# Token tiles in pairs beside the attention tail, the first inner layer inside the recurrence, and layer 1's first turns between the last outer products

## The chip, the cores and the metric

The kernel runs on one core of a Trainium2 chip. The metric is the device time of one execution in microseconds (us). The core's engines run their own queues in order and wait for one another on semaphores: TensorE (PE: matmuls and transpositions into PSUM), VectorE (DVE), ScalarE (ACT), GpSimd (POOL) and SyncE (SP), which issues the DMAs.

## The reference, cut to what matters

The input is 4 batches of 2048 tokens with 256 channels, fp32.

```python
def _L0_ffn_ref(x, ...):                     # 16 heads of 16 channels
    q, k, v = heads(Wq, bq), heads(Wk, bk), heads(Wv, bv)
    q_scaled = (q / norm(q) + query_embedding) * softplus(temperature)
    h = softmax(q_scaled @ k.T / sqrt(16)) @ v
    gates = softmax(h @ Wr.T + br); sw = softmax(h @ Ws.T + bs)
    # the top 3 of 15 gates and the two shared weights give one factor per token
    return (h * masked_gates.sum(-1)) @ Wp.T + bp

def _L0_attn_ref(x, ...):
    normed = _rms(x)
    k, v, r = normed @ Wk.T, normed @ Wv.T, sigmoid(normed @ Wr.T)
    def step(state, kvt):                    # kv = k * v, over the tokens
        return ew * state + kvt, state + eu * kvt
    x = x + mixer_scale * ((r * wkv) @ Wo.T)
    h = leaky_relu(_rms(x) @ Wfc.T, 0.5)     # 256 -> 1024
    return x + mlp_scale * (h * h @ Wmlp.T)  # 1024 -> 256

x = x + 0.5 * _L0_ffn_ref(_layernorm(x), ...)
x = x + _L0_attn_ref(_layernorm(x), ...)
x = x + 0.5 * _L0_ffn_ref(_layernorm(x), ...)
```

## The kernel before

A loop over the batches (`Fori`) holds three parts on each engine: `ffn` with layer 0, `recurrence`, and `ffn` with layer 1. The tokens of a batch are 16 tiles of 128 (t) or 4 chunks of 512 (c). Each engine's queue is written out by hand; the order in the code is the order on the engine, and semaphores (`wait_ge`, `then_inc`) are all that ties the engines together.

**ffn.** A front makes queries and keys and splits them in bf16 parts. Between them, `turn_next(c)` on TensorE transposes the normalised chunk c into banks 0 and 1, and `xt_copy(c)` on ScalarE copies it out. Then come 256 steps g (16 blocks of 16). In a step TensorE computes scores in two halves (`score`, L1517), ScalarE takes their exponentials in two halves (`exp_half`, L657), and `products(g-1)` multiplies those of the step before with the values (L1550). Beside all this a ring of 1024 score tiles runs ahead (`element`, L1539); VectorE takes each one's maximum (L1020). The ring ends at step TAIL = 235.

**The tail.** The last 21 steps have no ring. Beside the first 12 of them the finished attention output is processed a token tile at a time (`t < EARLY`, EARLY = 12): `turn(t)` (four transpositions into bank 1, L1580, between the two halves of the scores), `turned(t)` on VectorE (division by the denominator, L1041 and L1043, signals `hn_ready`), `back(t)` (two transpositions into bank 2, L1596), `turned_back(t)` on ScalarE, `project(t)` (into bank 3, L1606) and `read_y(t)` on ScalarE (L680, L681, signals `y_read`). A bank is written again only after its reader has signalled. After every four tiles VectorE has the gates of a chunk: `gates_in(c)`, then ScalarE's `gates_exp(c)`, `gates(c)`, `residual(c)`. In layer 0 `seam(c)` adds statistics, `first_norm(c)` and `first_rms(c)` follow, each behind a guess of an inverse root by ScalarE (`seam_guess`, `rms_guess`). In layer 1 VectorE takes the statistics of the next batch instead. ScalarE does all that stands in `behind(step)` after the step's second exponential, and what stands in `between(step)` between the two. The last four tiles (12 to 15) are turned and projected after the last step, in pairs already.

**recurrence.** For each chunk and each half kt of the channels: `gather(c)` on TensorE computes k, v and r (`columns`, L1376, banks 2 to 7); ScalarE copies k (`gather_k`, L769) and takes the exponential of r (`gather_r`, L774), GpSimd adds 1 (L544), ScalarE guesses the inverse (`invert`). VectorE runs the state (`state(c, kt)`, L1201 to L1214, `kv_read`) and multiplies by r (`weigh`, L1225 to L1230, `rw_ready`). `mix(c)` (L1367, banks 0 and 1) is the output product, `add_mix(c)` adds it to x1, `squares(c)` and `second_norm(c)` normalise. After the fourth chunk the inner layers follow: for each chunk 8 columns of 512 tokens (L1376 with `wfc`, banks 2 to 5), a hand-over ScalarE `Relu` (L865) - VectorE addition (L1274, `fc_read`) - ScalarE `Square` (L856), and `down(c)`, the outer product (L1730, banks 6 and 7), one chunk behind. VectorE adds it to x_res with statistics (`add_out`), and `normalise` makes layer 1's input. `down(3)` is TensorE's last, then layer 1 starts with transposing chunk 0.

## Time and profile before

| | us |
|---|---|
| median of 3 runs (lowest to highest) | 7118.49 (7114.78 to 7124.27) |
| the profiled execution: time | 7123.09 |
| its span, first to last instruction | 7121.3 |
| from one batch to the next | 1767 to 1768.3 |
| layer 0's ring in batch 0, up to | 751.2 |
| layer 0's tail (21 steps) | 751.2 to 820.0 |
| recurrence and inner layers, up to the last outer product | 820.0 to 1020.5 |
| layer 1's front up to its first ring element | 1020.5 to 1054.4 |
| layer 1's tail | 1729.6 to 1797.1 |

Durations of VectorE's blocks, from start to start of their operations in batch 0, layer 0:

| block | us |
|---|---|
| `turned(t)`: reciprocal and product | 0.7 |
| `gates_in`, `gates` | 1.0, 2.4 |
| `seam`: `residual` 1.7 and statistics 1.8 | 3.5 |
| `first_norm`, `first_rms` | 2.8, 1.9 |
| `state(c, kt)` | 2.9 |
| `weigh` of a chunk | 4.1 |
| `add_mix` | 1.2 |
| `second_norm`, with 0.5 of waiting for ScalarE's guess | 2.5 |
| an inner layer's addition (8 a chunk) | 0.7 |

In a timeline a row's first number is the start in us from the span's start and the second its length. Ends of matmuls are modelled and reach a little into the next ones, so a matmul's cost is read from start to start. What stands in brackets is the engine's idle time before the row and what ended it. A row with "x4" merges four instructions. Batch 0 stands for all four; the others repeat it to a few tenths of a microsecond, but for the clock of the last one's recurrence.

### The profile page before, as it was taken

To read this page: it belongs to the slowest core of one execution; us is meant where nothing else is said; L and a number is where in the kernel's file an instruction comes from. 1 tells how busy PE (TensorE), PEld (TensorE's weight loads), DVE (VectorE), ACT (ScalarE), POOL (GpSimd) and SP (SyncE) were. 2 spreads that over 40 slices of the span, in tenths; PEclk is the share of its full clock that TensorE was granted. 3 is DMA by queue.
4 is the path that set the end of the run, shared out by engine and by line. 5 is a ranking of instruction groups with operands and counts; after the bars stand their busy time and mean duration, and the time that the engine had idled before them with its cause. 6 is when DMAs were issued, how large, how long until landed. Compare 5 with 4: busy or idle time off the path is not lost.

```text
span 7121.3 us, 121880 instructions
## 1 busy us (share of the span) xinstructions
PE 6833.9 (96%) x47616; PEld 2391.7 (34%) x47616; DVE 6195.5 (87%) x12036; ACT 4750.9 (67%) x5959; POOL 211.5 (3%) x73
## 2 busy tenths in 40 slices
PE   6999999999899999999989999999999999999999
PEld 3222453223322245322342224532233222462223
DVE  7999749998799974999879997499978999659997
ACT  3777636777477763677747775367774777537777
POOL 0000000000000010000000001000000000000000
PEclk9999999999999999999999999999999999999999
DMA  5000012000400001100040000110104000021100
GB/s 160 19 19 1 1 45 63 19 19 13 131 19 19 1 1 56 52 19 19 13 131 19 19 1 1 62 46 19 31 10 122 19 19 1 1 67 41 27 23 13
DMA packets 186390, 242.94 MB, mean 34 GB/s; under 512 B 15552, under 2 KB 164032, under 8 KB 185792
## 3 DMA queue, kind: packets, MB, share of 16 engines
q1 hardware_dynamic: 185792, 234.91, 11.9%
q8 instruction: 382, 6.26, 0.4%
q14 instruction: 216, 1.77, 0.1%
HBM read 124.75 MB, written 109.05 MB: 33 GB/s over the span
## 4 chain that ended last, share of the span: by engine, by line
DVE 66%; PE 29%; ACT 2%; issue 2%; DVEq 0%; ACTq 0%
DVE pmax L1020 61%; PE ps L1517 5%; PE ps L1550 5%; PE ps L1376 4%; PE ps L1730 3%; PE ps L1539 2%; PE ps L1401 2%; PE ps L1606 2%; PE ps L1416 1%; PE ps L1580 1%; PE ps L1458 1%; ACT work L657 1%; PE ps L1367 1%; PE ps L1596 1%; DVE mrow L1012 1%
## 5 line engine op out<-in xcount | busy, mean ns | idle before, releaser
L1020 DVE TENSOR_REDUCE pmax<-ps 128x1 f32<-128x512 f32 x8192 | 5103.3, 684 | 98.7 <-PE ps L1539 53.0
L657 ACT ACTIVATE work<-ps 128x1024 f32<-128x1024 f32 x4096 | 4006.1, 1021 | 1214.0 <-PE ps L1517 1193.7
L1517 PE MATMUL ps<-work,k 64*128 64x512 bf16 (+1 forms) x16384 | 3204.4, 380 | 3.5 <-ACT work L657 2.1
L1539 PE MATMUL ps<-k,work 64*128 64x512 bf16 x8192 | 2782.8, 384 | 78.1 <-DVE pmax L1020 76.1
L1550 PE MATMUL ps<-work 128*32 128x512 f32 x16384 | 2182.6, 605 | 2.4 <-ACT work L657 2.4
L1517 PEld LDWEIGHTS ps<-work,k 64*128 64x128 bf16 (+1 forms) x16384 | 965.2, 94 | 2064.9 <-ACT work L657 1477.9
L1539 PEld LDWEIGHTS ps<-k,work 64*128 64x128 bf16 x8192 | 747.1, 93 | 1307.4 <-DVE pmax L1020 1031.1
L1550 PEld LDWEIGHTS ps<-work 128*32 128x32 f32 x16384 | 322.2, 108 | 496.7 <-issue 458.9
L1376 PE MATMUL ps<-work,wfc 128*128 128x512 f32 x512 | 223.2, 594 | 10.0 <-ACT work L565 10.0
L1730 PE MATMUL ps<-wmlp,work 128*128 128x256 f32 x1024 | 223.0, 379 | 0.0
L1041 DVE RECIPROCAL rden<-ps 128x16 f32<-128x16 f32 x128 | 32.8, 256 | 205.5 <-PE ps L1580 202.5
L586 ACT ACTIVATE work<-ps 128x512 bf16<-128x512 f32 x216 | 123.1, 599 | 124.1 <-PE ps L1458 86.1
L1730 PEld LDWEIGHTS ps<-wmlp,work 128*128 128x128 f32 x1024 | 193.9, 190 | 27.7 <-issue 1.9
L865 ACT ACTIVATE stage_words<-ps 128x512 f32<-128x512 f32 x128 | 76.4, 597 | 183.9 <-PE ps L1376 183.1
L1263 DVE TENSOR_TENSOR x_res<-x_res,ps 128x512 f32<-128x512 f32 x32 | 22.0, 687 | 190.8 <-PE ps L1730 190.8
L1401 PE MATMUL ps<-wq,work 128*128 128x256 f32 x512 | 156.9, 435 | 16.1 <-ACT work L591 16.1
L1274 DVE TENSOR_TENSOR stage_words<-stage_words,ps 128x512 f32<-128x512 f32 x128 | 86.8, 686 | 92.0 <-ACT stage_words L865 91.5
L544 POOL TENSOR_SCALAR work<-work 128x512 f32<-128x512 f32 x32 | 71.8, 2242 | 2716.8 <-ACT work L774 2716.8
L1606 PE MATMUL ps<-wprs,st_words 128*128 128x273 f32 x512 | 142.6, 404 | 7.8 <-ACT lg L681 5.0
L1428 PE MATMUL ps<-wv,work 128*128 128x256 f32 x512 | 143.1, 402 | 6.7
L605 ACT COPY work<-ps 128x256 f32<-128x256 f32 x128 | 47.6, 372 | 141.4 <-PE ps L1429 141.4
L1376 PEld LDWEIGHTS ps<-work,wfc 128*128 128x128 f32 x512 | 96.6, 190 | 127.1 <-issue 112.9
(149 smaller groups left out, 3391.2 us busy)
## 6 DMA issues: line engine op xcount, KB each, us to landing
q_lead<-work SPq DMA_DIRECT2D x128, 256.0 KB, 2.8
k<-k_lead SPq DMA_DIRECT2D x48, 512.0 KB, 6.6
work<-q_lead SPq DMA_DIRECT2D x48, 512.0 KB, 11.5
k_lead<-work SPq DMA_DIRECT2D x64, 256.0 KB, 2.8
q_rest<-work SPq DMA_DIRECT2D x64, 256.0 KB, 2.6
k_lead<-stage_words SPq DMA_DIRECT2D x64, 256.0 KB, 3.4
k<-k_rest SPq DMA_DIRECT2D x48, 256.0 KB, 7.7
work<-q_rest SPq DMA_DIRECT2D x48, 256.0 KB, 12.7
```

Source lines behind the costliest of these rows:

```text
L586: act.activation(stage[:, a, slot, :], ps[:, bank + a, :], ACT.Identity).then_inc(done, 1)
L657: act.activation(prob[:, g % 2, 2 * half:2 * half + 2, :], ps[:, E_BANK + 2 * half:E_BANK + 2 * half + 2, :], ACT.Exp)\
L1020: ve.tensor_reduce(pmax[:, at:at + 1], ps[:, bank, :], AX.X, ALU.max).then_inc(max_free, 1)
L1274: ve.tensor_tensor(z_relu[:, j % 2, :], z_relu[:, j % 2, :], ps[:, 2 + j % 4, :], ALU.add)\
L1376: last = pe.matmul(ps[:, bank, :], w[:, kt, m * P:(m + 1) * P], acts[:, kt, c * CH:(c + 1) * CH], start=kt == 0, stop=kt == KIN - 1)
L1401: pe.matmul(out, xn_t[:, kt, t * P:(t + 1) * P], wq[:, kt, :], start=kt == 0, stop=False)
L1428: pe.matmul(out, xn_t[:, kt, t * P:(t + 1) * P], wv[:, kt, :], start=kt == 0, stop=False)
L1517: return pe.matmul(ps[:, E_BANK + 2 * (h % LOW) + h // LOW, :], k6[rows, at_k:at_k + P], q6[rows, at_q:at_q + CH], start=not rest, stop=bo ...
L1539: pe.matmul(ps[:, bank, :], q6[lead_rows(h), at_q:at_q + P], k6[lead_rows(h), at_k:at_k + CH], start=True, stop=True).then_inc(max_ready, 1)
L1550: last = pe.matmul(ps[32 * h:32 * h + 2 * HD, O_BANK, :], v_words[:, at:at + 2 * HD], prob[:, g % 2, 2 * (h % LOW) + h // LOW, :], start=u ...
L1606: last = pe.matmul(ps[:, bank, 0:NOUT], h_t[:, t % TURNED, kt, :], wprs[:, kt, :], start=kt == 0, stop=kt == KIN - 1)
L1730: last = pe.matmul(ps[:, 6 + a, j * D:(j + 1) * D], hid[:, c % 2, m, t * P:(t + 1) * P], wmlp[:, m, :], start=m == 0, stop=m == HT - 1)
```

## The change

**Pairs.** Beside the tail, tiles go in pairs (0 and 1, 2 and 3, ...) at the steps TURN_STEPS = (1, 2, 3, 4, 6, 7). A step issues, after both halves of its scores: turn of the pair's first tile, projection of the first tile of the pair before the last, turning back of both tiles of the last pair in one bank, turn of the second tile, projection of the second. `turned_back` copies two tiles in one instruction. Banks and waits follow; the last projections use banks 7 and 1.

**VectorE's and ScalarE's order in the tail.** seam(2), first_norm(2) and first_rms(2) go ahead of turned(12); gates_exp(0), (1) and, in layer 1, (2) go between the two exponentials; state(0, 1) goes ahead of gates_in(3), seam(3) ahead of weigh(0). `copy_out` goes behind the step's other copies.

**The recurrence.** gather, invert and weigh are cut by kt. The first inner layer `up(0)` and its hand-over run right behind gather(3), ahead of mix(2) and mix(3); the second normalisations stand between the additions. `hid` and `z_relu` get other places in SBUF. The additions of x1 to x_res move into `add_out`.

**Layer 1's start.** `late_turn(0)` and `late_turn(1)` transpose layer 1's chunks 0 and 1 ahead of down(2) and down(3), and the queries wait only for the bank that they write.

```diff
+        TURN_STEPS = (1, 2, 3, 4, 6, 7)
+        LAST_Y = (7, 1)
...
+                def beside_tail(step):
+
+                    first, second, third = (pair_at(step - i) for i in range(3))
+                    if first is not None:
+                        turn(first)
+                    if third is not None:
+                        project(third)
+                    if second is not None:
+                        back(second)
+                    if first is not None:
+                        turn(first + 1)
+                    if third is not None:
+                        project(third + 1)
...
-                        if half == 0 and 0 <= g - TAIL < EARLY:
-                            turn(g - TAIL)
-                    if 0 <= g - TAIL - 1 < EARLY:
-                        back(g - TAIL - 1)
-                    if 0 <= g - TAIL - 2 < EARLY:
-                        project(g - TAIL - 2)
+                    if g >= TAIL:
+                        beside_tail(g - TAIL)
...
                 def between(step):
 
+                    if step == 5:
+                        gates_exp(0)
+                    if step == 8:
+                        gates_exp(1)
+                    if step == 11 and layer == 1:
+                        gates_exp(2)
+
+                def behind(step):
+
+                    t = pair_at(step - 2)
+                    if t is not None:
+                        read_y(t)
+                    back = pair_at(step - 1)
+                    if back is not None:
+                        turned_back(back)
+                    if t is not None:
+                        read_y(t + 1)
                     if layer == 0:
+                        if step == 8:
+                            seam_guess(b, 0)
+                        if step == 9:
+                            rms_guess(b, 0, ms_ready, rms_ready)
                         if step == 12:
-                            gates_exp(1)
-                        if step == 15:
                             seam_guess(b, 1)
...
                 copy_out(NC - 1)
                 if layer == 0:
                     gather_k(b, 0, 0)
+                    rms_guess(b, 2, ms_ready, rms_ready)
                 turned_back(EARLY)
...
                 if layer == 0:
                     gather_r(b, 0, 0)
-                    gather_k(b, 0, 1)
                     gather_r(b, 0, 1)
                 gates_exp(3)
...
+                state(3, 0)
+                state(3, 1)
+                hidden(0, 0, 1)
+                weigh(3, 0)
+                hidden(0, 1, 3)
+                weigh(3, 1)
+                hidden(0, 3, 5)
+                second_norm(1)
+                hidden(0, 5, HT)
+                add_mix(2)
+                add_mix(3)
+                hidden(1, 0, 2)
+                second_norm(2)
...
                 for a in range(KIN):
                     keys(0, a)
-                turn_next(1)
+                turn_next(1 + layer)
...
+                second_turn(0)
+                gather(3, 1)
+                up(0)
+                pe.wait_ge(r_exp, (b + 1) * KIN * C)
+                second_turn(1, (6, 7))
+                mix(2)
+                mix(3)
+                up(1)
+                pe.wait_ge(x2_ready, (b + 1) * 2 * C)
+                second_turn(2)
+                down(0)
+                up(2)
+                pe.wait_ge(mt_sb, b * KIN * C + KIN * 3)
+                second_turn(3)
+                down(1)
+                up(3)
+                late_turn(0)
+                down(2)
+                late_turn(1)
+                down(3)
```

What this does to the queues, at three places. First TensorE in the tail, one step before (scores with the turn between the halves, turning back, projection, outer product):

```order
L1517 MATMUL ps<-work,k 128x512 x4
L1578 REGISTER_ALU
L1580 MATMUL ps<-ident,work 128x128 x4
L1517 MATMUL ps<-work,k 128x512 x4
L1590 REGISTER_ALU
L1596 MATMUL ps<-ident,work 128x128 x2
L1606 MATMUL ps<-wprs,st_words 128x273 x2
L1550 MATMUL ps<-work 32x512 x4
```

and one step after (L1568 scores, L1631 turn, L1655 projection, L1645 turning back, L1601 outer product):

```order
L1568 MATMUL ps<-work,k 128x512 x8
L1629 REGISTER_ALU
L1631 MATMUL ps<-ident,work 128x128 x4
L1650 REGISTER_ALU
L1655 MATMUL ps<-wprs,st_words 128x273 x2
L1645 MATMUL ps<-ident,work 128x128 x4
L1629 REGISTER_ALU
L1631 MATMUL ps<-ident,work 128x128 x4
L1655 MATMUL ps<-wprs,st_words 128x273 x2
L1601 MATMUL ps<-work 32x512 x4
```

The turn moved out of the scores, each step carries two tiles or none, and the second projection stands after a second turn.

Second VectorE, around the turn of the last tiles in layer 0. Before, from turned(15) into first_norm(2):

```order
L74 REGISTER_ALU
L1043 TENSOR_TENSOR work<-ps,rden 128x256
L1039 REGISTER_ALU
L1041 RECIPROCAL rden<-ps 128x16
L74 REGISTER_ALU
L1043 TENSOR_TENSOR work<-ps,rden 128x256
L1165 REGISTER_ALU
L915 TENSOR_TENSOR newton<-var_eps,rstd 128x4
```

After, from first_rms(2) into turned(12):

```order
L945 TENSOR_SCALAR newton<-newton 128x4
L74 REGISTER_ALU
L946 TENSOR_TENSOR msq<-msq,newton 128x4
L74 REGISTER_ALU
L1191 TENSOR_SCALAR work<-k,msq 128x256 x4
L1067 REGISTER_ALU
L1069 RECIPROCAL rden<-ps 128x16
L74 REGISTER_ALU
L1071 TENSOR_TENSOR work<-ps,rden 128x256
```

The normalisation of chunk 2 moved ahead of the last four tiles.

Third TensorE in the recurrence, from transposing chunk 3 on. Before (L1367 mix, L1376 with ak, av, ar gather, with wfc the inner layer, L1358 transpositions):

```order
L1367 MATMUL ps<-ao,work 128x256 x8
L1699 REGISTER_ALU
L1701 REGISTER_ALU
L1376 MATMUL ps<-work,ak 128x512 x2
L1376 MATMUL ps<-work,av 128x512 x2
L1376 MATMUL ps<-work,ar 128x512 x2
L1376 MATMUL ps<-work,ak 128x512 x2
L1376 MATMUL ps<-work,av 128x512 x2
L1376 MATMUL ps<-work,ar 128x512 x2
L1367 MATMUL ps<-ao,work 128x256 x16
L1358 MATMUL ps<-ident,work 128x128 x8
L1376 MATMUL ps<-work,wfc 128x512 x8
```

After (L1417 mix, L1426 columns, L1408 transpositions):

```order
L1417 MATMUL ps<-ao,work 128x256 x8
L1762 REGISTER_ALU
L1763 REGISTER_ALU
L1426 MATMUL ps<-work,ak 128x512 x2
L1426 MATMUL ps<-work,av 128x512 x2
L1426 MATMUL ps<-work,ar 128x512 x2
L1408 MATMUL ps<-ident,work 128x128 x8
L1426 MATMUL ps<-work,ak 128x512 x2
L1426 MATMUL ps<-work,av 128x512 x2
L1426 MATMUL ps<-work,ar 128x512 x2
L1777 REGISTER_ALU
L1426 MATMUL ps<-work,wfc 128x512 x8
```

The inner layer's first columns moved ahead of mix(2) and mix(3), with one transposition of a second normalisation ahead of them.

## Rows read from the trace of the kernel before

**Rows 1.** The page, part 4: shares of the chain that ended last, by engine.

```profile
DVE 66%; PE 29%; ACT 2%; issue 2%; DVEq 0%; ACTq 0%
```

**Rows 2.** Windows: from:to, length, then busy time (count) of each engine, clock.

```profile
core 0: us, PE busy (x) PEld busy (x) DVE busy (x) ACT busy (x) POOL busy (x), PEclk, DMA share, GB/s
715.90:751.20 35.30, 35.12 (x283) 9.46 (x280) 34.97 (x58) 27.39 (x30) 0.00 (x0) 1.00 0.01 2
868.00:879.00 11.00, 8.91 (x27) 6.73 (x28) 10.65 (x17) 5.15 (x14) 1.81 (x1) 0.69 0.01 2
1020.00:1032.00 12.00, 8.64 (x33) 6.47 (x32) 7.14 (x27) 1.97 (x5) 4.10 (x3) 0.72 0.01 1
```

**Rows 3.** Timeline of TensorE, layer 0's tail: start, length, line, tiles, count [idle before].

```profile
755.64 0.66 PE L1580 MATMUL ps<-ident,work 128*128 128x128 f32 x4 [0.95 <-DVE work L1043]
...
762.63 0.66 PE L1580 MATMUL ps<-ident,work 128*128 128x128 f32 x4
763.22 0.61 PE L1517 MATMUL ps<-work,k 64*128 64x512 bf16 x4
763.76 0.44 PE L1596 MATMUL ps<-ident,work 128*128 128x128 f32 x2
764.04 1.09 PE L1606 MATMUL ps<-wprs,st_words 128*128 128x273 f32 x4
765.06 1.06 PE L1550 MATMUL ps<-work 128*32 128x512 f32 x8
766.05 0.61 PE L1517 MATMUL ps<-work,k 64*128 64x512 bf16 x4
...
801.00 1.05 PE L1517 MATMUL ps<-work,k 64*128 64x512 bf16 x8
```

**Rows 4.** The same timeline, VectorE and ScalarE in the tail.

```profile
763.33 0.26 DVE L1041 RECIPROCAL rden<-ps 128x16 f32<-128x16 f32 x1 [3.24 <-PE ps L1580]
...
801.66 1.94 ACT L657 ACTIVATE work<-ps 128x1024 f32<-128x1024 f32 x2 [0.57 <-PE ps L1517]
...
803.73 0.21 ACT L681 COPY lg<-ps 128x17 f32<-128x17 f32 x1
...
816.46 3.91 ACT L657 ACTIVATE work<-ps 128x1024 f32<-128x1024 f32 x4
```

**Rows 5.** Timeline of TensorE from the tail's end to the inner layer.

```profile
819.99 1.98 PE L1376 MATMUL ps<-work,ak 128*128 128x512 f32 x4
...
871.17 6.78 PE L1367 MATMUL ps<-ao,work 128*128 128x256 f32 x16 [0.73 <-ACT work L565]
...
888.09 3.62 PE L1367 MATMUL ps<-ao,work 128*128 128x256 f32 x16
...
905.98 14.00 PE L1376 MATMUL ps<-work,wfc 128*128 128x512 f32 x32 [1.14 <-ACT work L565]
...
922.23 7.99 PE L1376 MATMUL ps<-work,wfc 128*128 128x512 f32 x18 [1.37 <-ACT work L565]
```

**Rows 6.** Timeline of VectorE: the state's first operation, chunks 0, 1, 2.

```profile
834.92 0.69 DVE L1201 TENSOR_TENSOR work<-ps,stage_words 128x512 f32<-128x512 f32 x1
...
852.37 0.68 DVE L1201 TENSOR_TENSOR work<-ps,stage_words 128x512 f32<-128x512 f32 x1
...
869.15 0.68 DVE L1201 TENSOR_TENSOR work<-ps,stage_words 128x512 f32<-128x512 f32 x1
```

**Rows 7.** Timeline of TensorE at the start of layer 1.

```profile
1020.53 1.04 PE L1358 MATMUL ps<-ident,work 128*128 128x128 f32 x8
1024.93 2.04 PE L1401 MATMUL ps<-wq,work 128*128 128x256 f32 x4 [3.36 <-ACT work L591]
...
1037.41 0.39 PE L1439 MATMUL ps<-ones,bias_rows 128*128 128x512 bf16 x1 [0.62 <-DVE st_words L954]
...
1050.43 0.61 PE L1458 MATMUL ps<-stage_words,neg_ident 128*128 128x512 bf16 x2 [1.23 <-ACT stage_words L586]
```

**Rows 8.** Timeline of TensorE at the end of layer 1.

```profile
1806.84 1.16 PE L1606 MATMUL ps<-wprs,st_words 128*128 128x273 f32 x4 [0.63 <-ACT lg L681]
```

More of the change, by code:

```diff
@@ L1232, in recurrence @@
-                state(0, 0)
-                gates_in(3)
-                state(0, 1)
-                gates(3)
-                weigh(0)
-                seam(3)
-                state(1, 0)
-                first_norm(b, 3)
-                state(1, 1)
-                first_rms(b, 3)
-                weigh(1)
-                add_mix(0)
-                state(2, 0)
-                state(2, 1)
-                weigh(2)
-                add_mix(1)
-                second_norm(0)
-                state(3, 0)
@@ L1280, in recurrence, with late @@
-                add_out(C - 1)
-                normalise(b, x_res, xn_late, C - 2, b * 2 + 1)
-                normalise(b, x_res, xn_late, C - 1, b * 2 + 1)
+                def late(c):
+                    normalise(b, x_res, xn_late, c, b * 2 + 1)
+                state(0, 0)
+                state(0, 1)
+                gates_in(3)
+                gates(3)
+                seam(3)
+                weigh(0, 0)
+                weigh(0, 1)
+                state(1, 0)
+                first_norm(b, 3)
@@ L1284, in _ @@
+                late(1)
+                hidden(3, 4, HT)
+                add_out(2)
+                late(2)
+                add_out(3)
+                late(3)
             for c in range(C):
```

432 lines of the change are left out of this document (227 added, 205 removed).

## The prediction, made before the changed kernel ran

> **What bounds the kernel now.** First read the chain that ended last [rows 1]: two thirds of it is VectorE, one third TensorE. So there are stages with different limits, and the share says nothing about an edit until its stage is known. The windows show them [rows 2]. While the score ring runs, VectorE is busy 34.97 of 35.30 us: that stage, the bulk of the run, isn't touched. The change works on the rest of a batch: two tails (one a layer), the recurrence with its two inner layers, and the start of layer 1. In two stretches around TensorE's waits the granted clock averages 0.69 and 0.72, so a part of each ran at 1.2 GHz and not 2.4. Durations of VectorE's blocks come from the table in the section on the profile.
>
> The tail is TensorE's [rows 3]. From start to start, the turn of a token tile takes 0.59 us, half a step's scores 0.54, the turning back 0.28, the projection 1.02, the outer product 0.99: with both halves of scores 3.96 a step, with no gap. Twelve tiles at 0.59 + 0.28 + 1.02 = 1.89 are 22.7, 21 steps at 2.07 are 43.5, ring end and n1's transposes 1.3: 67.5 of work, against 68.8 from 751.2 to 819.99 [rows 2, 5]. The slack to win is 1.3 us, most of it one wait of 0.95 at 755.64.
>
> Then VectorE leads up to 906: its state of chunk 0 starts at 834.92, of chunk 1 at 852.37, of chunk 2 at 869.15 [rows 6]. TensorE's part in it is full of waits, and its mix of chunk 1 takes 6.78 us at half clock where the one at 888.09 takes 3.62 [rows 5]. From 905.98 to 1020.53 TensorE works through the inner layer almost without a gap [rows 5, 7]. At the layer's start it waits 3.36 us, then runs queries at half clock; 16.9 us pass from 1020.53 to the turned queries at 1037.41 [rows 7].
>
> **The tails: pairs (8 tails).** TensorE issues the same matmuls, 3.77 us a pair in place of 1.89 a tile. Nothing is saved, only the order changes, and waits appear. First, turn to turn: a turn starts at 762.63, VectorE's reciprocal at 763.33 [rows 3, 4]; with its 0.26 and a multiplication of some 0.4 the bank is free 1.55 us after the turn began. Where a projection stands between (steps 3, 4, 6) that is covered by 0.59 + 1.02; in steps 2 and 7 only 0.59 + 0.56 cover it: 0.4 each. In step 1 nothing does, but that wait exists today (0.95). Second, the second projection of a pair waits until ScalarE has copied the first one's result, and ScalarE does this behind the step's two exponentials: scores at 801.00, exponentials from 801.66, the last small copy at 803.73 for 0.21 [rows 3, 4], so TensorE goes on 3.1 us after the step began. In steps 5 and 8 it is there at 1.08 + 1.02 + 0.56 = 2.66: 0.4 each; in step 9 at 2.10: 1.0; in step 6 about 0.2. Sum 2.8. Eleven bare steps at the end in place of six cost ScalarE's pace, 3.91 for four exponentials [rows 4] with a gap of 0.28 behind, 4.19 for two steps against 4.14: 0.2 more. **+3.0 us a tail**; bounds 0 (every wait hidden) and +5 (step 1's kind of wait twice more).
>
> **From the tail to chunk 2 (layer 0).** What the pairs buy is time for VectorE: seam(2) and first_norm(2) now run beside the bare steps. What is left in front of turned(12) is first_rms(2), and its ScalarE guess stands behind copy_out and gather_k: columns, product, columns 4.8, copy 0.6, guess 0.5, then 1.9 of VectorE: 7.8 us after the tail's end, where turned(12) could otherwise start at 5.4. Then four tiles with their turn, 4.0: the state of chunk 0 starts 11.8 after the tail's end. Today it is 834.92 - 819.99 = 14.9 [rows 5, 6]. The 3.1 cancel the tail's 3.0. Next, today 17.45 pass to chunk 1 [rows 6]. In the new order: two states 5.7, wait for y 0.2, gates_in 1.0, a wait of 2.8 (gates_exp(3) is behind gather_r(0,1) on ScalarE, which is behind TensorE's last columns), gates 2.4, seam 3.5, weigh 4.1: 19.7. Chunk 1 is 2.2 late. By chunk 2, without the slow operations next to GpSimd's, 1.8 late: 871.
>
> **First inner layer inside the recurrence.** gather(3) ends today at 888.09, where a mix follows [rows 5]. With 1.8, second_turn(0) 0.9 and some 0.5 of hand-over, up(0) starts at 891.3 instead of 905.98. It lasts 13.7 like today (14.0 with its modelled end). VectorE takes hidden operations between weigh and second_norm there. Then second_turn(1), its norm 0.3 late, and mix(2), mix(3) 7.0: up(1) starts at 913.2 against 922.23 [rows 5], **-9.0 us**. TensorE's 1.72 us a column sets the layer's pace, not the hand-over. I keep the half clock at mix(1), since TensorE still waits 2.3 + 1.3 us there. Bounds of this term: 0, if VectorE's queue holds up(0) back, and -12.4, if the clock stays up (3.4).
>
> **Layer 1's start.** late_turn(0) and (1), 0.87 each, move ahead of the last products: -7.3 remains, the products end at 1013.2. Then queries follow at once (3.9), keys 3.9, a transposition 0.9. The turned queries wait for VectorE: the last addition 0.7, statistics 1.9, guess 0.5, late(3) 2.1, square sums 1.4, guess 0.7, refinement 1.5, scaling 1.3: 10.4 after the products, 10.5 with the hop, in place of 16.9 [rows 7]. **-6.4**, so 13.7 in all there. Behind it, turn_next(3) and its copy are gone: 0.87 and the wait of 1.23 at 1050.43 [rows 7] would give 2.1; the stores and loads that feed the ring's first element begin with the turned queries too, so I take **-1.5** (0 to -2.1). Everything later in this layer's prologue moves along.
>
> **Layer 1's end.** project(13) goes to bank 1 and no longer waits for y(12): the 0.63 at 1806.84 [rows 8]. **-0.6**. The loop's turn-round isn't touched.
>
> **The sum.** A batch: -13.7 - 1.5 in layer 0 and layer 1's start (the first tail is in it), +3.0 - 0.6 in the second tail: -12.8; four batches -51. From the profiled run's own 7123.1 that is 7072; its time lies 4.6 above the median 7118.5 of the runs, so the forecast for the median is **7067 us**, -0.7%.
>
> **Rivals.** (1) The tails' waits are hidden, since ScalarE's copies fit better than I have them: 8 x 3.0 less, 7043. For it: today's steps have no gap. Against it: ScalarE's order is exp, exp, then y. (2) The inner layer gains nothing: hidden(0,0) stands in VectorE's queue between the state and weigh(3,0); if up(0) comes late, weigh, mix and both second norms wait. Then -12.8 + 9.0 = -3.8 a batch, 7103. Against it: up(0) has its chunk ready when gather(3,1) ends. (3) The slower side: gates_exp(0) and (1) now stand between the two exponentials of steps 5 and 8, and guesses behind steps 8, 9, 12, 14 and 19. ScalarE is in order; one that waits for VectorE holds the exponentials, the scores and so the tail. By my placing, the tightest (gates_exp(0)) has 1.0 us to spare, the others 2.5 or more. The change turns slower where this costs 6.4 us more a tail (51 / 8); at 9 it is 7139. (4) The clock. The rows show it at half only around TensorE's waits of several us [rows 2, 5], and at 1.00 in the ring with its many small ones. If the tail's short waits let it fall twice a tail, each at mix(1)'s price (6.78 - 3.62 = 3.2), that is 6.3 x 8 = 51: no gain, 7118, and slower from the third time on.
> The Trainium skill, "TensorE: Matmul & The Clock Gate", section "A second HAM failure mode: psum-queue depth-cycling", speaks for rival 4: small idle gaps between groups of matmuls, caused by cycling through PSUM banks, made the clock swing between its two levels. By that rule the pairs, which reuse banks 1 and 3 within a step, would be dear; the ring's row, 35.12 of 35.30 busy at 1.00, doesn't bear it out for gaps this short.
>
> **How the numbers follow.** Forecast 0.60; rival 1 0.16; rival 2 0.12; rival 3 0.07; rival 4 0.05. The range for 8 in 10 reaches from rival 1 with the clock kept up at part of the mixes, 7035, to rival 2, 7104; it leaves out 3, 4 and little else. About 0.2% (14 us) is what a measurement of this kernel can tell from no change. Rival 2 lies on that line and is split: faster 0.60 + 0.16 + 0.06 = 0.82, same 0.06 + 0.01 of rival 4 = 0.07, slower 0.11.
>
> **What would show it.** In the new profile: the tail from ring end to first columns 71.8 us, not 68.8, with TensorE waiting for ScalarE's small copy in steps 5, 8, 9; VectorE idle near 2.8 before gates(3); the first column of the inner layer some 68 us after the tail's end (today 86); no half clock at layer 1's queries; turned queries 13.7 earlier against the ring. The forecast is wrong if the tail differs by over 2 us from that (16 us in all), or if mix(1) isn't where TensorE waits.

## The result: 7068 us after, 7121 before

| | before | after |
|---|---|---|
| median of the runs | 7121.23 us (7114.78 to 7124.27, 4 runs) | 7068.43 us (7063.61 to 7069.72, 4 runs) |
| profiled execution | 7123.09 us, span 7121.3 | 7067.39 us, span 7065.6 |
| mean granted clock | 0.988 | 0.990 |

The ratio is 0.9923, with a 95% interval of 0.9911 to 0.9936: 53 us less between the medians, 55 by the ratio. The forecast was 7067. That the total fits doesn't mean that its terms do, so each is read from the trace of after. Its tail begins 1.04 us earlier than before's (750.17 against 751.21), so only distances inside a batch are compared. First the windows of after, for [rows 2]: the ring is as it was, and half clock is still there in the second window. The third starts 10 us behind layer 1's start, where before it stood at that start: the half clock that lay on the queries is gone from there, and a shorter piece of it has come behind the turned queries.

```profile
core 0: us, PE busy (x) PEld busy (x) DVE busy (x) ACT busy (x) POOL busy (x), PEclk, DMA share, GB/s
715.90:751.20 35.30, 35.12 (x286) 9.36 (x285) 34.98 (x59) 28.00 (x30) 0.00 (x0) 1.00 0.01 2
868.00:879.00 11.00, 9.48 (x29) 7.15 (x30) 10.11 (x23) 5.78 (x16) 1.41 (x1) 0.69 0.01 2
1020.00:1032.00 12.00, 9.69 (x37) 5.50 (x38) 5.91 (x11) 4.35 (x8) 3.51 (x1) 0.86 0.39 133
```

The tail on TensorE, for [rows 3] (start, length, line, tiles, count, idle before). L1568 are scores, L1631 turns, L1655 projections, L1645 turning back, L1601 outer products. A pair step up to the next scores (the second turn and projection at 763.28 and 763.71 left out), then the projection that waits for ScalarE's small copy:

```profile
760.45 1.05 PE L1568 MATMUL ps<-work,k 64*128 64x512 bf16 x8
761.42 0.66 PE L1631 MATMUL ps<-ident,work 128*128 128x128 f32 x4
761.91 1.09 PE L1655 MATMUL ps<-wprs,st_words 128*128 128x273 f32 x4
762.84 0.60 PE L1645 MATMUL ps<-ident,work 128*128 128x128 f32 x4
...
764.73 1.07 PE L1601 MATMUL ps<-work 128*32 128x512 f32 x8
765.73 1.05 PE L1568 MATMUL ps<-work,k 64*128 64x512 bf16 x8
...
774.24 1.16 PE L1655 MATMUL ps<-wprs,st_words 128*128 128x273 f32 x4 [0.62 <-ACT lg L687]
```

The step lasts 5.28 us where the prediction put 5.84 together from before's rows.

From the tail's end on, for [rows 5, 6]: the columns after the last outer-product step of the tail, VectorE's waits for the third chunk's guess and before gates(3), the first state operation of chunks 0 and 2 (L1233), then mix(1) (L1417), up(0) and up(1) (L1426).

```profile
820.25 1.98 PE L1426 MATMUL ps<-work,ak 128*128 128x512 f32 x4
...
826.21 0.17 DVE L943 TENSOR_TENSOR newton<-msq 128x4 f32<-128x4 f32 x1 [4.55 <-ACT msq L568]
...
831.84 0.68 DVE L1233 TENSOR_TENSOR work<-ps,stage_words 128x512 f32<-128x512 f32 x1
...
842.01 0.22 DVE L1096 TENSOR_REDUCE gsm<-lg 128x4 f32<-128x60 f32 x1 [2.72 <-ACT lg L692]
...
868.63 0.68 DVE L1233 TENSOR_TENSOR work<-ps,stage_words 128x512 f32<-128x512 f32 x1
...
871.48 5.79 PE L1417 MATMUL ps<-ao,work 128*128 128x256 f32 x16 [0.68 <-ACT work L573]
...
888.28 13.90 PE L1426 MATMUL ps<-work,wfc 128*128 128x512 f32 x32
...
910.16 13.90 PE L1426 MATMUL ps<-work,wfc 128*128 128x512 f32 x32
```

Up to mix(1) the two kernels run alike, counted from the tail's end (51.2 us). From there to up(1) 51.1 us became 38.7. Before, TensorE waited four times in that stretch, 8.9 us in all; 5.61 of them stood ahead of mix(3), whose row [rows 5] doesn't show:

```profile
897.31 5.65 PE L1367 MATMUL ps<-ao,work 128*128 128x256 f32 x16 [5.61 <-DVE k L1193]
```

Now it waits 0.17. And mix(3) ran mostly at half clock, 5.65 us where mix(2) took 3.62; now mix(2) and mix(3) together take 7.07. So of the 12.3 us that up(1) gained in this batch, 8.7 are waits, some 2 the clock in mix(3) and 1.0 the clock in mix(1) (6.62 to 5.63, which differs from batch to batch). In the other batches up(1) gained 11.1 to 11.6.

Layer 1's start, for [rows 7]: queries right behind the products, at full clock; the turned queries (L1489) wait 2.95 us for VectorE; then the ring's first element.

```profile
1010.12 1.03 PE L1451 MATMUL ps<-wq,work 128*128 128x256 f32 x4
...
1021.87 0.39 PE L1489 MATMUL ps<-ones,bias_rows 128*128 128x512 bf16 x1 [2.95 <-DVE st_words L982]
...
1038.70 0.39 PE L1590 MATMUL ps<-k,work 64*128 64x512 bf16 x2
```

The account of a batch (first batch, us; each number is the difference of the same two starts in both traces):

| stretch | predicted | measured |
|---|---|---|
| layer 0's tail, first scores to columns | +3.0 | +1.3 (68.78 to 70.08) |
| columns to up(1) | -12.0 | -12.3 (102.24 to 89.91) |
| up(1) to the products' end, with two late turns | +1.7 | +1.7 |
| products' end to turned queries | -6.4 | -5.1 (16.88 to 11.75) |
| turned queries to the ring's first element | -1.5 | -0.1 (16.96 to 16.83) |
| layer 1's ring | 0 | -1.2 |
| layer 1's tail, first scores to last turns | +3.0 | +1.5 (70.40 to 71.87) |
| last turns to the next batch's queries | -0.6 | 0.0 (17.60 both) |
| sum | -12.8 | -14.2 |

The prediction's sum has the tail's 3.0 inside its -9.0 for up(1); here they stand apart. Over all four batches the spans differ by 55.7, 13.9 a batch.

The ring's -1.2 goes with the clock and not with the change; in the third and fourth batch it is +0.3 and -0.2. Some 60 to 85 us behind its first element every ring has a stretch at half clock, longer or shorter, and the ring's length goes with it. Here is that window in the first and third batch before, and in the first after (columns as above):

```profile
1114.40:1139.40 25.00, 22.65 (x116) 6.15 (x115) 23.38 (x44) 11.71 (x15) 0.00 (x0) 0.80 0.60 160
4650.80:4675.80 25.00, 22.09 (x127) 6.39 (x128) 24.70 (x46) 12.66 (x17) 0.00 (x0) 0.93 0.63 162
1098.70:1123.70 25.00, 22.18 (x122) 6.29 (x120) 24.29 (x45) 12.15 (x16) 0.00 (x0) 0.86 0.58 156
```

The rings last 675.2, 673.8 and 674.1 us. In the 52 rings of layer 1 in all profiled runs, a clock of 0.93 goes with 673.3 to 673.8 us, 0.86 with 673.6 to 674.6, 0.80 with 674.8 to 675.3, 0.73 with 675.1 to 675.5 (c7_memset's three are 677.1, with more half clock at their start) and 0.66 with 676.2 to 676.4. What decides the clock there isn't shown.

### The profile page after: what moved, and what is told of

The parts are those of the page before. It is cut to its first block, busy times and chain, and to the rows that moved or that the text cites. A ratio compares the mean times of both kernels' runs of the same rounds, so it can differ in the third digit from the quotient of the medians.

```text
span 7065.6 us, 121816 instructions
## 1 busy us (share of the span) xinstructions
PE 6802.9 (96%) x47616; PEld 2392.7 (34%) x47616; DVE 6194.6 (88%) x12036; ACT 4741.3 (67%) x5911; POOL 208.3 (3%) x73
## 4 chain that ended last, share of the span: by engine, by line
DVE 67%; PE 27%; issue 2%; ACT 2%; SPq 0%; DMA 0%; POOL 0%; DVEq 0%; ACTq 0%; POOLq 0%
DVE pmax L1048 62%; PE ps L1568 5%; PE ps L1601 5%; PE ps L1426 4%; PE ps L1792 3%; PE ps L1590 2%; PE ps L1655 2%; PE ps L1451 1%; PE ps L1466 1%; ACT work L667 1%; PE ps L1631 1%; PE ps L1508 1%; PE ps L1408 1%; PE ps L1417 1%; DVE mrow L1040 1%
## 5 line engine op out<-in xcount | busy, mean ns | idle before, releaser
L1568 PE MATMUL ps<-work,k 64*128 64x512 bf16 (+1 forms) x16384 | 3189.7, 380 | 3.0 <-ACT work L667 1.1
L1601 PE MATMUL ps<-work 128*32 128x512 f32 x16384 | 2181.9, 605 | 1.8 <-ACT work L667 1.8
L1568 PEld LDWEIGHTS ps<-work,k 64*128 64x128 bf16 (+1 forms) x16384 | 969.2, 94 | 2079.4 <-ACT work L667 1497.0
L1601 PEld LDWEIGHTS ps<-work 128*32 128x32 f32 x16384 | 322.1, 108 | 494.2 <-issue 487.8
L1426 PE MATMUL ps<-work,wfc 128*128 128x512 f32 x512 | 222.3, 592 | 0.0
L840 ACT ACTIVATE work<-ps 128x512 f32<-128x512 f32 x128 | 76.4, 597 | 149.9 <-PE ps L1426 147.1
L1655 PE MATMUL ps<-wprs,st_words 128*128 128x273 f32 x512 | 144.5, 410 | 20.7 <-ACT lg L687 17.3
L1267 DVE TENSOR_TENSOR work<-work,ps 128x512 f32<-128x512 f32 x128 | 86.4, 686 | 62.5 <-ACT work L840 61.9
L1408 PE MATMUL ps<-ident,work 128*128 128x128 f32 x512 | 72.4, 288 | 69.8 <-DVE st_words L1390 46.0
## 6 DMA issues: line engine op xcount, KB each, us to landing
work<-q_rest SPq DMA_DIRECT2D x48, 256.0 KB, 12.8
```

Of the source, the lines that this page charges most:

```text
L1408: last = pe.transpose(ps[:, banks[kt], j * P:(j + 1) * P], src[:, c * TPC + j, kt * P:(kt + 1) * P], ident[:, :])
L1426: last = pe.matmul(ps[:, bank, :], w[:, kt, m * P:(m + 1) * P], acts[:, kt, c * CH:(c + 1) * CH], start=kt == 0, stop=kt == KIN - 1)
L1568: return pe.matmul(ps[:, E_BANK + 2 * (h % LOW) + h // LOW, :], k6[rows, at_k:at_k + P], q6[rows, at_q:at_q + CH], start=not rest, stop=bo ...
L1601: last = pe.matmul(ps[32 * h:32 * h + 2 * HD, O_BANK, :], v_words[:, at:at + 2 * HD], prob[:, g % 2, 2 * (h % LOW) + h // LOW, :], start=u ...
L1655: last = pe.matmul(ps[:, bank, 0:NOUT], h_t[:, t % TURNED, kt, :], wprs[:, kt, :], start=kt == 0, stop=kt == KIN - 1)
```

## The experiments

All are timed against the kernel before on the same chip. The differences from the changed kernel's 7068 are differences of medians; by the ratios to before they come out up to 5 us otherwise, so a few us between two kernels say little. "Half clock in mix(1)" is read from the distance between mix(1) and the next columns: 3.56 us at full clock, more when a part ran at half; the changed kernel has 5.63, 6.05, 6.09 and 6.37 in its four batches.

**Late turns undone.**

```diff
-                turn_next(1 + layer)
+                turn_next(1)
...
-                late_turn(0)
                 down(2)
-                late_turn(1)
                 down(3)
```

> The changed kernel, but layer 1 turns its first two chunks at its own start again, as before, instead of between the last outer products. The sum's theory: the changed kernel reaches the turned queries 11.75 us after the last product where it was 16.9 before, so about 5 us a batch come back, and up to 2 more from the half clock in that stretch: +20 to +28 us on the changed kernel's 7068, 7088 to 7096. The rival, that the copies of keys and queries through the DMA queues set the ring's start and the turns were hidden anyway: at most +1 us a batch, 7068 to 7072.

Measured: 7076.9 us, ratio 0.9939 [0.9925, 0.9952], 8 us over the changed kernel. Neither expectation holds.

```profile
1011.43 2.05 PE L1446 MATMUL ps<-wq,work 128*128 128x256 f32 x4 [3.36 <-ACT work L578]
...
1023.18 0.38 PE L1484 MATMUL ps<-ones,bias_rows 128*128 128x512 bf16 x1
```

The rows are TensorE's; the products end at 1007.03. The wait of 3.36 and the half clock are back, and 16.15 us pass to the turned queries instead of 11.75: 4.4 us, near the 5 I put down. But the expectation left out that the two late turns stop costing their 1.76 among the products, and counted the half clock on top of a distance that already held it. 4.4 less 1.76 is 2.7 a batch; mix(1) at 5.24 in three batches, instead of 5.6 to 6.4, gives some of it back, and 8 us over four batches remain between the medians (3.9 between the profiled executions; this kernel's, 7071.3, is one of its two fastest). And there is no wait at 1023.18: with TensorE late, VectorE was ready. In the changed kernel it is the other way round, so the limit at layer 1's start had moved to VectorE.

**First inner layer behind the fourth mix.**

```diff
-                up(0)
-                pe.wait_ge(r_exp, (b + 1) * KIN * C)
-                second_turn(1, (6, 7))
                 mix(2)
                 mix(3)
+                up(0)
+                pe.wait_ge(r_exp, (b + 1) * KIN * C)
+                second_turn(1, (6, 7))
                 up(1)
```

ScalarE's and VectorE's steps (relu, square, hidden, second norms) follow it in their lists.

> The changed kernel, but the first inner layer (up(0), eight column products) stands behind the fourth output product of the recurrence instead of between the third and fourth gather and mix work; the first turned chunk stays where it is. The sum's theory: TensorE waits for VectorE's third and fourth chunk of state again while it has nothing to do, 9 us a batch, +36 us on 7068: 7095 to 7106. The rival, that the inner layer gains nothing itself and the shorter seam to the output products came from VectorE being early: 7066 to 7075.

Measured: 7113.7 us, 0.9993 [0.9984, 1.0002]. Nearly all of the change's gain is gone: 45 us.

```profile
899.17 5.88 PE L1415 MATMUL ps<-ao,work 128*128 128x256 f32 x16 [6.94 <-DVE k L1226]
...
922.72 15.69 PE L1424 MATMUL ps<-work,wfc 128*128 128x512 f32 x32 [3.06 <-ACT work L573]
```

up(1) starts 102.2 us after the tail, as before the change (102.24), and 12.3 later than in the changed kernel (89.9). That is more than the 9 I expected from the prediction's term, because that term also held the tail's 3.0. The wait ahead of mix(3) is back, 6.94 us, and with it the half clock in mix(3), 5.88. up(1) waits 3.06 us here and then lasts 15.69 instead of 13.90; these 1.8, in two of the four batches, are this variant's own. The spans of the two profiled runs differ by 51.7 us, about 4 x 12.3 and part of that. The rival falls.

**The first turn of a pair between the score halves.**

```diff
-                    if first is not None:
-                        turn(first)
...
+                        if half == 0 and g >= TAIL and pair_at(g - TAIL) is not None:
+                            turn(pair_at(g - TAIL))
```

> The changed kernel, but in the six pair steps of a tail the first turn stands between the two halves of the scores again instead of behind them; everything computed is the same. Theory of the change of kind (a bf16 score on 64 rows followed by an fp32 matmul, or the reverse, costs some 0.1 us more than two of one kind in a row): two more changes in 6 steps of 8 tails, 96 of about 0.1 us, against 8 tails x 2 waits of 0.37 us that go: +9.6 - 5.9, 7068 to 7078, and steps 3 and 4 go from 5.28 to about 5.5 us. The rival, that the saving of 0.55 us in a pair step comes from the pair of back turns alone and not from the change of kind: steps 3 and 4 stay at 5.28 and the waits go, 7060 to 7065.

Measured: 7068.8 us, 0.9927 [0.9913, 0.9940], no difference, and a tail of 70.06 against 70.08 in layer 0 (72.07 against 71.87 in layer 1). Steps 3 and 4 are 5.58 and 5.59 instead of 5.28, as the theory of the change of kind had it:

```profile
760.33 0.61 PE L1568 MATMUL ps<-work,k 64*128 64x512 bf16 x4
760.87 0.66 PE L1631 MATMUL ps<-ident,work 128*128 128x128 f32 x4
761.46 0.61 PE L1568 MATMUL ps<-work,k 64*128 64x512 bf16 x4
762.00 1.19 PE L1655 MATMUL ps<-wprs,st_words 128*128 128x273 f32 x4
...
765.91 0.61 PE L1568 MATMUL ps<-work,k 64*128 64x512 bf16 x4
```

The rest of the step is as in the rows of after. The same 36 matmuls take 0.30 us more for two more changes between a bf16 score on 64 rows and an fp32 matmul on 128: 0.15 each. Two halves of scores apart take 0.54 each, together 0.97; the turn takes 0.59 between them and 0.49 behind them. Step 6 is 0.53 longer, of which 0.35 are two new waits. Steps 1, 2 and 7 are 0.46, 0.34 and 0.33 shorter, since the early turn saves their waits (0.37 in 2 and 7, 0.54 of 0.81 in 1), so the time stands still. The rows show the cost of a change; whether it belongs to the type, the rows or the weights isn't told apart.

**The pairs alone, and all but the pairs.** c5_single joins before's tails and their surroundings to the changed kernel's recurrence and late turns; c6_pairs is the changed kernel with before's recurrence and before's turns in layer 1.

> The kernel before's tails, with a token tile in each step and the fourth quarter's work around the tail's end in its old order, joined to the changed kernel's recurrence, inner layer and late turns. Theory that the pairs are no part of the gain: a tail is 1.3 us shorter again (68.8 for 70.1), in layer 1 that arrives whole, and in layer 0 the third chunk of state stood 118.0 us after the tail's first step before and 118.5 after, so nothing to 1 us arrives there: 4 x (-1.3 to -2.3), 7058 to 7064. The rival, that the pairs free VectorE and ScalarE for the first inner layer to move forward: the state of the first chunk comes 3.3 us later after the tail and the inner layer with it, 4 x (+3.3 - 2.6), up to 4 x 3.3: 7071 to 7081.

> The kernel before with the pairs alone: the changed kernel's tails and its order around the tail's end, and before's recurrence, inner layer and layer 1's turns at its start. Theory that the pairs are no part of the gain: +1.3 us in layer 1's tails and 0 to 1 in layer 0, 4 x (1.3 to 2.3) on 7120: 7125 to 7130. The rival, that they free VectorE for the recurrence: -0.7 to -3.3 us a batch, 7107 to 7117.

Measured: without the pairs 7052.7 us, 0.9907 [0.9891, 0.9922], 16 us **less** than the changed kernel and below both expectations (the runs spread over 13 us, the intervals of the two overlap); with the pairs alone 7124.8 us, 1.0009 [1.0000, 1.0018], 5 more than before. Both say the same: the pairs are no part of the gain. The rows of c5_single, from the tail's end (TensorE), the state of chunk 2 (VectorE) and up(0):

```profile
817.74 1.98 PE L1417 MATMUL ps<-work,ak 128*128 128x512 f32 x4
...
867.33 0.68 DVE L1224 TENSOR_TENSOR work<-ps,stage_words 128x512 f32<-128x512 f32 x1
...
886.99 3.60 PE L1417 MATMUL ps<-work,wfc 128*128 128x512 f32 x8
```

Its tail started at 748.95. Chunk 2 comes 118.4 us after that, up(0) 138.0; in the changed kernel 118.5 and 138.1. So in layer 0 the work that the pairs let VectorE do early was worth just what they cost. In layer 1 nothing uses it, and the tail is 1.46 longer: 5.8 us over four batches. The profiled execution of c5_single, its slowest, is 8.5 us under the changed kernel's. There mix(1) takes 3.56 in three batches, but mix(0) runs partly at half clock in the same three (5.3 to 6.8 us for 3.7), so the half clock moved more than it went; up(1) comes 0.9 to 2.4 us earlier in them, from the tail's first step. The other runs have no trace, but their mean granted clocks are on record: 0.990 and 0.991 for 7056.6 and 7058.9 us, 0.993 for 7045.5 and 7048.8. So the clock goes with the spread of c5_single, and how much of the 16 us is the pairs beyond these 5.8 isn't shown.

**Two instructions moved on ScalarE.** Both waits of VectorE in the rows of after stand for a small ScalarE operation queued behind something that it doesn't need. c4_quick makes both moves, c10_guess the first alone, c11_gates the second alone.

```diff
+                if layer == 0:
+                    rms_guess(b, 2, ms_ready, rms_ready)
                 copy_out(NC - 1)
                 if layer == 0:
                     gather_k(b, 0, 0)
-                    rms_guess(b, 2, ms_ready, rms_ready)
...
+                gates_exp(3)
                 if layer == 0:
                     gather_r(b, 0, 0)
                     gather_r(b, 0, 1)
-                gates_exp(3)
```

> The changed kernel with two instructions moved on ScalarE in layer 0: the guess for the third chunk's norm ahead of the tail's last copy, and the exponential of the fourth chunk's gates ahead of the two exponentials of the receptance. The theory of the chain over VectorE (first norm, turned, back, state, gates): TensorE's wait of 1.7 us before the back turn and about 2.2 us of VectorE's 2.7 us wait before the gates go, and 2 to 3 us of it arrive at the first inner layer: 4 batches, -8 to -12 us, 7056 to 7060. The rival, that TensorE's own work or GpSimd's reciprocals (0.25 us later) set the start of the first inner layer: 7066 to 7069.

> The changed kernel with the first of c4_quick's two moves alone: the guess for the third chunk's norm ahead of the tail's last copy. Theory that c4_quick's 27 us are the chain over VectorE (1.9 us a batch here, 2.3 from the other move) and 2 us a batch of TensorE clock that comes back when the third chunk of state is early: 4 x -1.9 = 7061, and 7053 if the clock comes back with this move alone. The rival, that the moves hide each other (each alone gains nothing, since the other wait takes its place): 7066 to 7069.

> The changed kernel with the second of c4_quick's two moves alone: the exponential of the fourth chunk's gates ahead of the two of the receptance. Theory of the chain: 4 x -2.3 = 7059, and 7051 if the clock comes back in the second output product with this move alone. The rival, that the moves hide each other: 7066 to 7069.

Measured: c4_quick 7041.2 us, 0.9890 [0.9875, 0.9905]; c10_guess 7052.1, 0.9903 [0.9886, 0.9919]; c11_gates 7053.4, 0.9906 [0.9889, 0.9922]. 27, 16 and 15 us for two moved instructions, well over what I expected for c4_quick. Its rows, for the same places:

```profile
820.66 1.98 PE L1427 MATMUL ps<-work,ak 128*128 128x512 f32 x4
...
830.32 0.68 DVE L1234 TENSOR_TENSOR work<-ps,stage_words 128x512 f32<-128x512 f32 x1
...
838.09 0.22 DVE L1097 TENSOR_REDUCE gsm<-lg 128x4 f32<-128x60 f32 x1 [0.33 <-ACT lg L692]
...
865.06 0.68 DVE L1234 TENSOR_TENSOR work<-ps,stage_words 128x512 f32<-128x512 f32 x1
...
867.84 3.72 PE L1418 MATMUL ps<-ao,work 128*128 128x256 f32 x16 [1.49 <-ACT work L573]
...
882.58 13.90 PE L1427 MATMUL ps<-work,wfc 128*128 128x512 f32 x32
```

After the tail's end chunk 0 comes 9.7 us (it was 11.6), the gates 17.4 (21.8), chunk 2 44.4 (48.4), up(0) 61.9 (68.0). The two waits stood in one row of work, so they add to 4.0; the expectation took 2 to 3, as if TensorE's work would catch the rest. The last 2.1 are clock: mix(1) has 3.56 in all four batches, so the chain gave 16 us of the 27 and the clock most of the rest. Window of c4_quick around it (the columns as above): clock 1.00, where the changed kernel's had 0.69.

```profile
864.00:875.00 11.00, 8.85 (x35) 5.69 (x34) 10.14 (x22) 6.04 (x17) 1.92 (x1) 1.00 0.01 2
```

The single moves bring chunk 2 forward by about 2 us each, so they don't hide each other. Each has mix(1) at full clock in one batch of four and at 5.07 to 5.25 in the others, still under the changed kernel's 5.6 to 6.4; that makes up most of the rest of their 16 and 15 us. So the clock belongs to neither move alone. TensorE's waits just ahead of mix(1) have a part in it: in the five kernels with 0.7 and 1.5 us there (c4_quick, c7_memset, c8_spread, c9_best, c11_gates) it was at full clock in 13 of 20 batches, in the five with 2.1 and 0.7 to 0.9 (the changed kernel, c1_front, c2_inner, c3_switch, c10_guess) in 1 of 20. But they don't settle it: with the same two waits c4_quick has full clock in 4 batches of four, c7_memset in 3, and c11_gates and c9_best in 1 each. What else decides isn't shown, and that c4_quick had all four is partly luck.

**Layer 1's start: the fill and the spread.** Both stand on c4_quick. c7_memset starts GpSimd's fills of k's rows of ones at another point; c8_spread takes four VectorE operations out of the way.

```diff
-                gp.wait_ge(xn_ready, (s + 1) * C)
+                if layer == 0:
+                    gp.wait_ge(xn_ready, (s + 1) * C)
+                else:
+                    gp.wait_ge(out_read, b * 2 * C + 2 * C - 1)
+                waited(gp)
+                for pair in range(2):
...
+                    gp.memset(by_half[row:row + SHIFT, 0, 1, :], 1.0).then_inc(v_ones, 1)
+                if layer == 1:
+                    gp.wait_ge(xn_ready, (s + 1) * C)
...
-                for pair in range(2):
...
-                    gp.memset(by_half[row:row + SHIFT, 0, 1, :], 1.0).then_inc(v_ones, 1)
```

```diff
                 part("k", 0, 0)
+                if layer == 1:
+                    spread(b, x_res, xn_late, 3, s)
...
                 add_out(3)
-                late(3)
+                sharpen(b, 3, b * 2 + 1)
```

> The kernel of c4_quick with GpSimd's two fills of k's rows of ones in layer 1 (7.1 us) begun when the last inner layer's first sum is read, some 12 us earlier, instead of with VectorE's work on the first query norms. Theory of the shared stall: VectorE's newton step of 128x64 that overlaps their start takes 2.03 us for 0.2, so the wait for the turned queries falls from 2.95 us to 1.1 to 2.0 and the half clock that follows it is shorter: 4 x (-1 to -2.8) on 7041, 7030 to 7037. The rival, that the long step has another cause or that the ring's start goes by the copies through the DMA queues: 7040 to 7042, the step still 2.03 or the ring's first element where it was.

> The kernel of c4_quick with VectorE's spread of the last normed chunk in layer 1 (four operations, 1.38 us) behind the first scaled queries instead of ahead of their sums of squares. Theory that VectorE's row of work from the last outer product to the scaled queries sets the turned queries: their wait falls by 1.2 us, and the ring starts by up to that earlier, 4 x -1.2 on 7041: 7036 to 7039. The rival, that the copies through the DMA queues or the products of keys set the ring's start: 7040 to 7043.

Measured: c7_memset 7031.1 us, 0.9877 [0.9862, 0.9892]; c8_spread 7023.8, 0.9867 [0.9852, 0.9882]: 10 and 17 us under c4_quick. First the changed kernel's rows (GpSimd, then VectorE), then c7_memset's:

```profile
1016.41 7.13 POOL L534 MEMSET k<- 2x4096 bf16 x2
...
1017.94 2.03 DVE L945 TENSOR_SCALAR newton<-newton 128x64 f32<-128x64 f32 x1
1020.00 0.23 DVE L946 TENSOR_TENSOR rnorm<-rnorm,newton 128x64 f32<-128x64 f32 x1
```

```profile
1000.26 7.13 POOL L536 MEMSET k<- 2x4096 bf16 x2 [113.00 <-DVE x_res L1285]
...
1013.90 0.19 DVE L953 TENSOR_SCALAR newton<-newton 128x64 f32<-128x64 f32 x1
...
1015.99 0.39 PE L1497 MATMUL ps<-ones,bias_rows 128*128 128x512 bf16 x1 [1.12 <-DVE st_words L990]
```

The step of 2.03 us ends at 1019.97, when the first of the two fills (3.50 us each) ends, 1019.91; it is the same in all four batches. Moved away from the fill it takes 0.19, and the wait for the turned queries falls from 2.95 to 1.12: by the 1.83 that the step lost. In c8_spread the row of work is shorter and the step runs before the fill starts (its wait is on the spread): 0.20, no wait at all, and the ring's first element 24.4 us after the products instead of 28.8:

```profile
1011.18 0.20 DVE L946 TENSOR_SCALAR newton<-newton 128x64 f32<-128x64 f32 x1
...
1013.28 0.39 PE L1492 MATMUL ps<-ones,bias_rows 128*128 128x512 bf16 x1
...
1028.51 0.59 PE L1511 MATMUL ps<-work,neg_ident 128*128 128x512 bf16 x2 [1.96 <-DVE work L963]
1029.03 0.39 PE L1593 MATMUL ps<-k,work 64*128 64x512 bf16 x2
```

I had expected 1.2 a batch, from the spread alone; the step behind the fill (1.8) and the half clock that followed the wait (four key matmuls at 2.65 in c4_quick, 1.88 here) came with it. Not all of the 4.3 stays: from the ring's first element to the last turns c8_spread takes 748.2 us where c4_quick takes 746.0, c7_memset 749.0. The loss goes with the stretch at half clock 60 to 85 us into the ring that every kernel here has (c8_spread, then c4_quick; columns as above):

```profile
1089.00:1114.00 25.00, 22.59 (x101) 6.14 (x100) 22.13 (x41) 10.32 (x14) 0.00 (x0) 0.66 0.54 146
```

```profile
1093.20:1118.20 25.00, 22.17 (x122) 6.30 (x120) 24.29 (x45) 12.19 (x16) 0.00 (x0) 0.86 0.61 160
```

So the first batch keeps 2 to 3 us of the 4.3, and the spans of these two runs differ by 18.3, 4.6 a batch: in the other batches more is kept, and in c8_spread's second the clock there is 0.86 and the ring 673.6 us long. For c7_memset the profiled run lies only 3.8 under c4_quick's; its 10 us hold for the median, with runs from 7025.5 to 7039.8. Why an earlier start meets a lower clock there in most batches stays open. What the start of the ring itself still waits for is a staging copy of VectorE (1.96).

**A version from what was learned.** Single tiles in the tail, the changed kernel's order behind it, both moves on ScalarE, the late spread.

> The kernel of c5_single (a token tile in each step of the tail) with the changed kernel's order behind the tail, the two moves of c4_quick on ScalarE and the late spread of c8_spread. Theory that the pairs cost 1.3 us a tail and the other parts stand by themselves: c8_spread's 7024 less what the pairs cost in eight tails, 8 x 1.3 = 10, or up to 15 as c5_single stood to the changed kernel: 7009 to 7016. The rival, that without the pairs the third chunk's norm is too late behind the tail (seam work ends 2.3 us after it instead of 6 us before it) and the first chunk's state comes 2 to 3 us later: 7018 to 7026.

Measured: 7015.8 us (7013.7 to 7018.9), 0.9852 [0.9835, 0.9868]. That is 106 us under before and 53 under the changed kernel, at the upper end of the first expectation. It beats c8_spread by 8 and not by 10 to 15; mix(1) takes 5.1 to 5.25 in three of its batches, where c8_spread had 3.56 in all, which is 5 us.

## Where the prediction was right and where it wasn't

- **The inner layer in the recurrence: right, and by far the largest gain.** "68 us after the tail's end (today 86)" came out at 68.0, the wait before gates(3) at 2.72 for 2.8, the state of chunk 0 at 11.6 for 11.8, the state of chunk 2 at 48.4 for 48.0, all counted from the tail's end. c2_inner takes 45 of the 53 us back. The prediction counted mix(2) and mix(3) at full clock (7.0 together) and so had the end of mix(3)'s half clock, some 2 us, in its sum without naming it. mix(1) it took at today's half clock, and 1.0 better in the first batch was the clock's chance.
- **The tails: right places, wrong size.** The waits stand where the prediction put them: 0.37 in steps 2 and 7, 0.62 in steps 5 and 8 (for 0.4), 0.92 in step 9, none in step 6 (for 0.2): 2.9 for 2.8. The step that failed is the sentence "TensorE issues the same matmuls, 3.77 us a pair in place of 1.89 a tile. Nothing is saved". The durations of [rows 3] were start to start, and so held the price of the next matmul being of another kind. In a pair step there are two fewer of these changes, and it takes 5.28 for 5.84. By c3_switch they are 0.30 of that 0.56; the rest wasn't taken apart. +3.0 became +1.3 and +1.5, which is 1.7 and 1.5 off, close to the 2 us at which the prediction called itself wrong.
- **Layer 1's start: right direction, too much.** -6.4 and -1.5 became -5.1 and -0.1; from the first tail's start the turned queries come 14.5 us earlier, for 13.7. The chain over VectorE was the right one. Its terms as written add up to 10.1, not 10.4; it measured 11.75, longer by the step that stood 1.8 us behind GpSimd's fill. Before, the same step had 0.98, which no row of the prediction shows. The further 1.5 was there, but the clock took it back: the prediction had no half clock in this front, and behind the wait of 2.95 it fell to half for a while (0.86 in the window). Where it stayed up, the stretch from the turned queries to the ring's first element took 15.3 to 15.6 us instead of 16.7 to 17.1 (one batch each of c5_single, c10_guess and c11_gates, all with the changed kernel's order here).
- **Layer 1's end: right, and hidden by the clock in the first batch.** The wait is gone, and the next batch's first turn starts 14.96 us after the last turns instead of 15.48. But it then runs wholly at half clock and takes 1.97 us where it took 1.44 (the first row is before's, the second after's), and so the next queries start after 17.60 as before. In the next two batches they start 0.3 and 1.2 us earlier.

```profile
1815.47 1.44 PE L1358 MATMUL ps<-ident,work 128*128 128x128 f32 x8 [4.25 <-issue]
```

```profile
1799.59 1.97 PE L1408 MATMUL ps<-ident,work 128*128 128x128 f32 x8 [4.61 <-issue]
```

- So two errors of the first batch, 3.2 us in the tails (put too dear) and 3.3 at layer 1's start and end (gain put too high), cancelled, and the ring's 1.2 came on top by the clock. That is luck: the forecast of 7067 owes its fit to it as much as to the 12 us that were right.
- **The rivals.** The tails' waits weren't hidden (1), the inner layer gained (2), ScalarE's placing held (3). The clock (4) kept its level in the tails: the short waits there didn't cost it, so the rule of the Trainium skill quoted above, from "TensorE: Matmul & The Clock Gate", section "A second HAM failure mode: psum-queue depth-cycling", isn't borne out for gaps of 0.4 to 0.9 us. Where it does fall is at mix(1), as assumed, and in places that the prediction didn't name: behind the turned queries' wait, in the ring and at layer 1's end. That it could be had back at mix(1), 2 us a batch, was only a bound of the prediction.

## What to carry over

Read a wait's end and then the queue of the engine that releases it: a small operation behind something that it doesn't need was worth 8 us by the chain, and 15 with the clock, twice here, more than the pairs that were built to give VectorE time. When a term is made of start-to-start durations, ask what the neighbour was: a new order changes that price too. After a big gain look at the same place again; the limit had moved from TensorE's turns to VectorE's row of work at layer 1's start. And before you explain a difference of 1 or 2 us a batch, compare the granted clock of the stretch in every batch of both runs: at mix(1), in the ring and at layer 1's end the clock alone moved the time by about that much.

## What the runs showed of the hardware

- A VectorE operation with a scalar, from SBUF to SBUF (128x64, fp32), doesn't end before the GpSimd fill that it meets: 2.03 and 0.98 us for 0.20, both ending within 0.06 us of a fill's end (in the kernel before, 1034.53 + 0.98 = 1035.51 against 1035.46), and so in every batch of both kernels. Neighbouring operations on two tensors (0.23) and casts from PSUM kept their time beside the fills. The Trainium skill, "SBUF — State Buffer", section "SBUF: two separate sides", says that VectorE and GpSimd share one pair of ports under an exclusive lock, held for a whole instruction, for VectorE's two-port modes. The trace agrees that the fill holds the operation up to its very end; in which mode that operation runs it doesn't show.
- A change between bf16 matmuls on 64 rows and fp32 ones on 128 cost TensorE 0.15 us in steps 3 and 4 of the tail (0.30 for two, c3_switch).
- Waits of 0.37 to 0.92 us, six in a tail of 70 us, left TensorE's granted clock at 1.00. Waits of 2.15 and 0.68 us in a stretch of 11 us (868 to 879) went with 0.69.
- The clock at one and the same place differed between batches of one run and between kernels that are equal up to there (mix(1): 3.56 us in three batches of c7_memset and 5.24 in one; the window in layer 1's ring: 0.66 to 0.93). The spread of the runs goes with it: c7_memset's took 7025.5, 7031.0, 7031.3 and 7039.8 us at mean granted clocks of 0.994, 0.992, 0.992 and 0.990.
